# Three up-projections of the second feed-forward placed inside attention's tail, its second half's norm spread over ScalarE and GpSimd

**Profile.** How to read it: one execution, slowest core, us unless ns; L and a number is a source line. 1 busy time by engine, 2 the same in 40 slices (tenths; PEclk the granted TensorE clock), 3 DMA queues, 4 the chain that set the end, 5 groups by cost and what they waited for, 6 DMA issues and landing times.

```text
span 1707.8 us, 26800 instructions
## 1 busy us (share of the span) xinstructions
PE 1641.3 (96%) x9355; PEld 966.9 (57%) x9355; DVE 1254.5 (73%) x2407; ACT 1228.0 (72%) x1919; POOL 1131.9 (66%) x749
## 2 busy tenths in 40 slices
PE   4998999999999999999999999998999999999998
PEld 2565445555555555555555555554566566786565
DVE  7878667777777777777777777776787778877676
ACT  7866888888888888888888888884654443444432
POOL 1775778878878878878888888883763223662222
PEclk9998999999999999999999999999999999999999
DMA  8012777788788688788788787785001210001001
GB/s 293 1 50 62 124 132 143 129 153 161 126 152 162 126 151 160 130 153 162 126 153 153 125 145 146 130 141 99 1 2 59 64 42 1 1 2 30 27 10 50
DMA packets 580508, 174.05 MB, mean 102 GB/s; under 512 B 543243, under 2 KB 579350, under 8 KB 580246
## 3 DMA queue, kind: packets, MB, share of 16 engines
q1 hardware_dynamic: 580374, 172.33, 52.0%
HBM read 35.94 MB, written 2.10 MB: 22 GB/s over the span
## 4 chain that ended last, share of the span: by engine, by line
PE 78%; DVE 6%; ACT 2%; issue 1%; POOL 1%; SPq 0%; DMA 0%; DVEq 0%; POOLq 0%; ACTq 0%
PE banks L1913 24%; PE banks L1914 24%; PE banks L1915 24%; PE banks L1988 1%; PE banks L1989 1%; DVE X L1754 1%; DVE mo_h L1741 1%; PE banks L2025 1%; DVE nmax L1569 1%; PE banks L2026 1%; PE banks L1923 1%; PE banks L2080 1%; PE banks L2242 0%; DVE x L1270 0%; POOL Pl L761 0%
## 5 line engine op out<-in xcount | busy, mean ns | idle before, releaser
L761 POOL TENSOR_TENSOR Pl<-Pm,Ph 128x1024 f16<-128x1024 f32 x256 | 546.7, 2136 | 49.2 <-ACT Ph L1022 48.3
L1012 ACT ACTIVATE Pm<-banks,nbias,s_scale 128x1024 f32<-128x1024 f32 x256 | 308.1, 1204 | 124.6 <-DVE nbias L1571 124.6
L1569 DVE TENSOR_REDUCE nmax<-banks 128x1 f32<-128x1024 f32 x256 | 312.7, 1221 | 105.8 <-PE banks L1915 104.6
L1022 ACT ACTIVATE Ph<-Pm 128x1024 f16<-128x1024 f32 x256 | 268.4, 1048 | 1.3
L740 POOL TENSOR_TENSOR rp_b<-rp_s,rope 128x512 f32<-128x512 f32 x128 | 162.8, 1272 | 140.6 <-ACT rp_s L989 140.5
L1608 DVE SCALAR_TENSOR_TENSOR X<-banks,rinv,X 128x256 f32<-128x256 f32 x256 | 112.7, 479 | 156.7 <-PE banks L1915 156.7
L814 POOL TENSOR_TENSOR mT_lo<-mo_h,mT_hi 128x512 f16<-128x512 f32 x72 | 83.8, 1164 | 214.1 <-ACT mT_hi L1125 213.8
L1913 PE MATMUL banks<-QK_hi 128*128 128x512 f16 x512 | 196.1, 383 | 2.7 <-POOL QK_lo L747 1.9
L1913 PE MATMUL banks<-PT_hi,V_hi 128*128 128x512 f16 x512 | 194.8, 381 | 3.8 <-DMA PT_lo<-Pl 3.8
L1914 PE MATMUL banks<-QK_lo,QK_hi 128*128 128x512 f16 x512 | 194.8, 380 | 0.0
L1915 PE MATMUL banks<-PT_hi,V_lo 128*128 128x512 f16 x512 | 194.7, 380 | 0.0
(11 more groups left out here) (251 smaller groups left out, 4143.3 us busy)
## 6 DMA issues: line engine op xcount, KB each, us to landing
moe_raw<-in_L_ffn_W SPq DMA_DIRECT2D x72, 128.0 KB, 2.3
w_all<-in_L_attn_w_qkv SPq DMA_DIRECT2D x3, 2048.0 KB, 15.8
a_raw<-in_L_attn_w_qkv SPq DMA_DIRECT2D x24, 256.0 KB, 3.1
PT_hi<-Ph SPq DMA_TRANSPOSE x256, 3.4
PT_lo<-Pl SPq DMA_TRANSPOSE x256, 3.4
raw_gu<-in_L_ffn_w_gate_up SPq DMA_DIRECT2D x2, 1024.0 KB, 7.1
X<-in_L_attn_x SPq DMA_DIRECT2D x2, 1024.0 KB, 12.7
o_raw<-in_L_attn_w_out SPq DMA_DIRECT2D x8, 256.0 KB, 3.4
```

Of the source, the lines that this page charges most:

```text
L761: nc.gpsimd.tensor_tensor(Pl[:, z % 4, :], Pm[:, k, :], Ph[:, z % 4, :], ALU.subtract).then_inc(pl_done.sem, 1)
L1012: nc.scalar.activation(Pm[:, k, :], two_banks[z % 2][:], ACT.Exp, bias=nbias[:, z:z + 1], scale=s_scale[:], accum_out=rsum[:, z:z + 1]).th ...
L1022: nc.scalar.activation(Ph[:, z % 4, :], Pm[:, (base * SLOTS + z) % 3, :], copy).then_inc(ph_done.sem, 1)
L1569: nc.vector.tensor_reduce(nmax[:, z:z + 1], two_banks[z % 2][:], AX, ALU.max, negate=True).then_inc(max_done.sem, 1)
```

**Starting point.**

| what | value |
|---|---|
| time, median of 3 (lowest to highest) | 1708.14 us (1707.77 to 1708.39) |
| profiled execution: its own time, its span | 1709.58 us, 1707.8 us |
| TensorE busy in the span | 1641.3 us (96%) |
| VectorE, ScalarE, GpSimd busy | 1254.5, 1228.0, 1131.9 us |
| 1160 to 1180 us: TensorE busy, granted clock | 15.52 of 20 us, 1.00 |
| 1180 to 1200 us: TensorE busy, granted clock | 17.23 of 20 us, 0.91 |
| 1200 to 1220 us: TensorE busy, granted clock | 18.48 of 20 us, 1.00 |
| the second half's four normalisations on VectorE | 2.37 us from 1197.62 us |
| ScalarE's table load ahead of the first silu | 1.28 us from 1189.81 us |

**Task.**

```python
x = x + 0.5 * _L0_ffn_ref(_layernorm(x), L0_ffn_w_gate_up, L0_ffn_w_proj)
x = x + _L0_attn_ref(_layernorm(x), L0_attn_w_qkv, L0_attn_w_out)         # 16 heads of 128
x = x + 0.5 * _L0_ffn_ref(_layernorm(x), L0_ffn_w_gate_up, L0_ffn_w_proj) # the third layer
...
def _L0_ffn_ref(x, w_gate_up, w_proj):
    gate, up = jnp.split(x @ ternary_quant(w_gate_up).T, 2, axis=-1)       # 1024 each
    return rms_norm(jax.nn.silu(gate) * up) @ ternary_quant(w_proj).T
```

**Patch.** In step 3 of the tail TensorE runs `up(0)` and `up(1)`, ahead of part 12 of the products with V, and in step 8 `up(2)`, ahead of the output projection. ScalarE and VectorE take silus 0 and 1 and products 0 and 1 in step 4, silu 2 and product 2 in step 8. VectorE also takes low half 0 and product 3 in step 9, ahead of that step's additions to x. The second half's four normalisations go from VectorE (behind product 1) to ScalarE (behind the fifth square), with a shift `-mean * rstd` made on VectorE behind product 4; GpSimd's root goes from the beginning of the layer to behind its first two sums; the transposes go from behind `up(4)` to behind `up(6)`. In memory the tiles of Q and K take the place that those of the transposed probabilities had.

```diff
+    QK_hi = sb("QK_hi", [P, 2, 2, S], fp16)
+    QK_lo = sb("QK_lo", [P, 2, 2, S], fp16)
     PT_hi = sb("PT_hi", [P, 2, TT, HALF], fp16)
     PT_lo = sb("PT_lo", [P, 2, TT, HALF], fp16)
-    QK_hi = sb("QK_hi", [P, 2, 2, S], fp16)
-    QK_lo = sb("QK_lo", [P, 2, 2, S], fp16)
...
+    TAIL_UPS, TAIL_PRODUCTS = {3: (0, 1), 8: (2,)}, {4: (0, 1), 8: (2,)}
+    UPS_IN_TAIL, SILUS_IN_TAIL, PRODUCTS_IN_TAIL = 3, 3, 4
...
 # GpSimd, feed-forward
-                rsqrt_ln(0, l, 1)
+                if f == 0:
+                    rsqrt_ln(0, l, 1)
...
                     if ht:
                         sum_squares(s)
+                    if (f, s) == (1, 2):
+                        rsqrt_ln(0, l, 1)
...
 # ScalarE, feed-forward
-                    silu(s)
+                    if f == 0 or s >= SILUS_IN_TAIL:
+                        silu(f, s)
...
                         square(s - 1)
                     if f and s == 5:
+                        act.wait_ge(ffn_shift.sem, 1)
+                        for t in range(TPH, TT):
+                            nc.scalar.activation(XN[:, t, :], X[:, 0, t, :], ACT.Identity, bias=shift[:, 0, t:t + 1],
+                                                 scale=rstd[:, 0, t:t + 1]).then_inc(xn_ready.sem, 1)
+                    if f and s == 6:
                         ln_hi(0, l, 1)
...
 # ScalarE, tail
+                    if body == "tail" and s in TAIL_PRODUCTS:
+                        for k in TAIL_PRODUCTS[s]:
+                            silu(1, k)
...
 # VectorE, feed-forward
-                    product(s)
+                    if f == 0 or s >= PRODUCTS_IN_TAIL:
+                        ffn_product(f, s)
...
+                    if f and s == 4:
+                        tiles = slice(TPH, TT)
+                        dve.wait_ge(ln_rstd.sem, ln_rstd.at(0, NHALF * l + 2))
+                        nc.vector.scalar_tensor_tensor(shift[:, 0, tiles], mean[:, 0, tiles], -1.0, rstd[:, 0, tiles],
+                                                       ALU.mult, ALU.mult).then_inc(ffn_shift.sem, 1)
...
-                    if f and s == 1:
-                        ln_normalise(0, l, 1)
-                    if f and s == 5:
+                    if f and s == 6:
                         ln_lo(0, l, 1)
...
 # VectorE, tail
+                    if body == "tail" and s in TAIL_PRODUCTS:
+                        for k in TAIL_PRODUCTS[s]:
+                            ffn_product(1, k)
+                    if body == "tail" and s == TAIL - 1:
+                        ffn_lo(1, 0)
+                        ffn_product(1, 3)
...
 # TensorE, feed-forward
-                    up(s)
+                    if f == 0 or s >= UPS_IN_TAIL:
+                        up(f, l, s)
...
-                    if s == (4 if f else 3):
+                    if s == (6 if f else 3):
                         if f:
                             pe.wait_ge(x_added.sem, x_added.before(0, l))
                         transpose_x(0, l, 1)
...
 # TensorE, tail
                     part, d = pv_part(s)
+                    if body == "tail" and s in TAIL_UPS:
+                        pe.wait_ge(exp_done.sem, of(exp_done, SLOTS, -1))
+                        for k in TAIL_UPS[s]:
+                            up(1, 2, k)
                     if has_before(body) if d else has_slots(body):
                         times_v(part, d)
```

More of the change, by code:

```diff
@@ L256, in build_program @@
     place["at"] = phase0
+    QK_hi = sb("QK_hi", [P, 2, 2, S], fp16)
+    QK_lo = sb("QK_lo", [P, 2, 2, S], fp16)
+    assert hT_at <= place["at"]
     PT_hi = sb("PT_hi", [P, 2, TT, HALF], fp16)
     PT_lo = sb("PT_lo", [P, 2, TT, HALF], fp16)
-    QK_hi = sb("QK_hi", [P, 2, 2, S], fp16)
-    QK_lo = sb("QK_lo", [P, 2, 2, S], fp16)
     V_hi = sb("V_hi", [P, 2, TT, 2 * HD], fp16)
@@ L453, in build_program @@
         ln_shift = signal("ln_shift", NHALF)
+        ffn_shift = signal("ffn_shift", 1)
         xn_ready = signal("xn_ready", NLN * TT, stages=NLN)
@@ L917, in _, with silu @@
                                      copy).then_inc(setup_copied.sem, 1)
+            def silu(f, s):
+                act.wait_ge(gate_ready.sem, gate_ready.in_head(f, s + 1))
+                if s >= 2:
+                    act.wait_ge(h_ready.sem, h_ready.in_head(f, s - 1))
+                nc.scalar.activation(ff_s[:, s % 2, :], bank[2 * (s % 2)], ACT.Silu).then_inc(silu_done.sem, 1)
             def down_weights(i):
@@ L923, in ffn @@
             def ffn(f, l):
[L924 to L928, removed]
                 def hi(s):
@@ L1335, in _, with ffn_lo, ffn_product @@
             group_scale(2)
+            def ffn_lo(f, s):
+                dve.wait_ge(h_hi_done.sem, h_hi_done.in_head(f, s + 1))
+                at = (slice(None), s // FT % NHALF, s % FT, slice(None))
+                nc.vector.tensor_tensor(hT_lo[at], ff_h[:, s % 3, :], fl(hT_hi[at]), ALU.subtract).then_inc(h_lo_done.sem, 1)
+            def ffn_product(f, s):
+                dve.wait_ge(up_ready.sem, up_ready.in_head(f, s + 1))
+                dve.wait_ge(silu_done.sem, silu_done.in_head(f, s + 1))
+                if s >= 3:
+                    if (s - 3) % FT in POOL_LO[f][(s - 3) // FT]:
+                        dve.wait_ge(h_lo_pool.sem, lo_before_pool[f] + lo_by_pool(f, s - 3) + 1)
+                    else:
+                        dve.wait_ge(h_lo_done.sem, lo_before_vector[f] + lo_by_vector(f, s - 3) + 1)
+                nc.vector.tensor_tensor(ff_h[:, s % 3, :], bank[2 * (s % 2) + 1], ff_s[:, s % 2, :],
+                                        ALU.mult).then_inc(h_ready.sem, 1)
             def down_weights(i):
@@ L1414, in ffn @@
             def ffn(f, l):
[L1415 to L1430, removed]
                 def mean_squares(phase):
@@ L1461, in ffn @@
                         (mask, signed, quantised, difference)[s](2)
-                    if s and (s - 1) % FT not in POOL_LO[f][(s - 1) // FT]:
-                        lo(s - 1)
+                    if f and s == 4:
[3 more added lines that the diff above has]
+                                                       ALU.mult, ALU.mult).then_inc(ffn_shift.sem, 1)
+                    if s > f and (s - 1) % FT not in POOL_LO[f][(s - 1) // FT]:
+                        ffn_lo(f, s - 1)
                     if phase:
@@ L1514, in ffn @@
                         late_scales()
-                lo(NS - 1)
+                ffn_lo(f, NS - 1)
                 if f == 0:
@@ L1965, in x_ready, with up @@
                 pe.wait_ge(xT_done.sem, xT_done.at(b, l * LN_GROUPS + DC * (half + 1)))
+            def up(f, l, s):
+                phase, ht = s // FT, s % FT
+                b, half = PHASES[phase]
+                if ht == 0:
+                    x_ready(b, l, half)
+                if s >= 2:
+                    pe.wait_ge(h_ready.sem, h_ready.in_head(f, s - 1))
+                if (f, s) == (0, 4):
+                    pe.wait_ge(setup_copied.sem, 1 + N_GU_ACT)
+                    pe.wait_ge(setup_copied_v.sem, N_GU_V)
+                for o, sig in ((0, gate_ready), (FF, up_ready)):
+                    to = bank[2 * (s % 2) + (o > 0)]
+                    for c in range(DC):
+                        w = WguT[:, c, o + ht * P:o + (ht + 1) * P]
+                        nc.tensor.matmul(to, w, x16[:, b, c, half, 0, :], start=c == 0, stop=False)
+                        last = nc.tensor.matmul(to, w, x16[:, b, c, half, 1, :], start=False, stop=c == DC - 1)
+                    last.then_inc(sig.sem, 1)
             def ffn(f, l):
@@ L1970, in ffn @@
                     pe.wait_ge(setup_copied_v.sem, 1)
[L1971 to L1990, removed]
                 def squares(phase):
```

**Effect.** The kernel needs nearly the same time, 0.3% less.

The kernel with the change takes 1703.99 us (median of 13, 1702.47 to 1706.94), the one before 1708.39 us in the same comparison. The ratio is 0.997 with a 95% interval of 0.9963 to 0.9978, that is 5.1 us less (3.8 to 6.3, each times 1708.39); the two medians differ by 4.4 us.

A forecast was written before the change was run, and what follows sets the result against it. TensorE was taken to set the time: 3.1 + 1.7 + 1.5 = 6.3 us won, less about 0.3 overrun and about 1 lost behind, with a 0.78 us wait vanishing; in all about 6 us, giving 1702.2 us, range 1700.3 to 1705.0.

The forecast's parts named there:

- The holes and their filling: TensorE in attention's tail: three up-projections of 1.74 us fill idle waits of 3.1 and 1.5 us, overrunning by about 0.3 us.
- The slow stretch: TensorE behind the first wait: about nine matmul steps at 0.43 instead of 0.22 us, costing some 1.7 us, expected to go.
- What is given back: Behind the tail: late ScalarE normalisations bring waits for product four, transposes and second half's x; about 1 us lost.
- The wait for product 4: TensorE behind the tail: a wait of roughly 1.2 us for product four, as ScalarE's normalisations start late.
- The wait for the squares' sum: TensorE's 0.78 us wait for this sum should vanish, since GpSimd starts its sums earlier.
- The norm's move: Behind the tail: ScalarE's four normalisations start late, part of about 1 us lost.
- The strongest way to the slower side: Before the second half's up-projections: longer norm chain, several microseconds' wait, clock falls, kernel 1712 us; chance of slower 0.04.

**Why the prediction was right, and where it was off.**

**Main cause.** The change is 5.1 us faster (ratio 0.997, 0.9963 to 0.9978) because TensorE does three up-projections in two holes of attention's tail in which it stood idle (3.1 and 1.5 us by the profile), and because the clock no longer falls behind the first hole. From the last product with V ahead of the first hole to the fourth up-projection it took 20.35 us before and takes 13.49 us now, 6.86 us less. Of that, 1.69 us are the clock: the twelve matmuls behind the hole took 4.09 us and take 2.40 us. The rest is the 5.35 us that the three took behind the tail, less 0.17 us by which the first two overrun their hole; the third costs nothing, as the output projection starts 1.88 us behind the last product with V in both kernels. Then 1.77 us are given back up to the twelfth up-projection, so that the whole stretch, from that product with V to the twelfth up-projection, is 5.09 us shorter (35.55 against 40.64).

**The holes and their filling: right, a little small.** The prediction counted idle time, 3.1 + 1.7 + 1.5 us less 0.3, and came to 6.0 us for the holes and the slow matmuls together; measured were 6.9. Counting the work displaced is better: the matmuls that leave the path (5.35 us with their small gaps) less the overrun. A wait that the profile gives begins only at the modelled end of the last matmul and is shorter than the distance between starts.

**The slow stretch as a cost of the hole: right.** In the kernel before, with the sixteen matmuls of the first two up-projections run once more, uselessly, in the first hole, the ratio was 0.9985 (0.9976 to 0.9994); the granted clock between 1180 and 1200 us was 1.00 instead of 0.91, and the stretch lost 1.58 us, against 1.7 less 0.2 expected. A rival, that the landing of the transposed probabilities slows the matmuls, falls with that: they land there as before. The two spacings, 0.43 and 0.22 us for 512 columns, are 1.2 and 2.4 GHz. The Trainium skill (TensorE: Matmul & The Clock Gate, Part 1) gives 1.2 GHz for the idle and 2.4 GHz for the busy state of the clock, and the trace agrees.

**What is given back: the term that was mis-sized.** The prediction put the loss behind the tail at about 1 us, in waits of 1.2 us for product 4 (the fifth, which frees banks for the seventh up-projection), 0.9 us for the transposes and 0.8 us for the second half's x, less those of before. From the fourth to the ninth up-projection it was 2.8 us (13.98 against 11.17). The wait for product 4 is 1.87 us instead of the 1.2 forecast, and from the up-projection ahead of the transposes to the one behind them it took 4.02 us (1196.43 to 1200.45), where it was 2.61, since ScalarE began the four normalisations only at 1197.72 and takes 2.08 us for them. They stand behind the fifth square, which itself waits for product 4. The wait for the squares' sum vanished as forecast, and with the smaller gaps around it gave 1.0 us back. So 0.9 us more was won than forecast, and about 1.5 us more given back (1.77 against 1 less the 0.78 of the squares' sum); that the errors point opposite ways is luck, and brings the total, 5.1 us against about 6, nearer than its parts.

Part of the lateness of product 4 stands in the trace of the change. VectorE's first low half, ahead of product 3 and the last additions, took 1.27 us beside a sum on GpSimd (VectorE's row, then GpSimd's):

```profile
1190.39 1.27 DVE L1356 TENSOR_TENSOR hT_lo<-ff_h,hT_hi 128x512 fp32r<-128x512 f32 x1
```

```profile
1189.84 1.27 POOL L707 TENSOR_TENSOR sq_sum<-sq_sum,ff_sq 128x512 f32<-128x512 f32 x1 [14.21 <-ACT ff_sq L948]
```

In the run with the up-projections in the tail, the norm on VectorE and GpSimd held until it was done, GpSimd stood idle there, the same low half took 0.67 us, and the variance behind the additions began 0.60 us sooner (17.79 instead of 18.39 us behind the last product with V). By estimate that is most of the 0.67 us by which the wait for product 4 exceeded its forecast; no run changes this alone.

**The norm's move: what the prediction did not weigh.** It treated the move of the normalisations to ScalarE as a price of the change, something that would come late. With that move and GpSimd's later root, but no up-projection in the tail, the ratio was 1.0001 (0.9992 to 1.001), so they are no gain by themselves. With the three up-projections in the tail, but the normalisations back on VectorE and the root first, it was 1.0004 (0.9996 to 1.0013): no gain either. TensorE then waits 7.7 us for product 4, which stands behind VectorE's four normalisations, and the granted clock falls to 0.76. More than half of that is contention: the normalisations took 5.29 us next to GpSimd's sums, and 1.38 us when GpSimd was held until they were done, which shortened the stretch by 3.37 us of the 6.35 us lost against the whole change. The ratio was then 0.9985 (0.9976 to 0.9994), so part of the gain stays even with the norm on VectorE.

The strongest way to the slower side that the prediction named was a longer norm chain over the shift and ScalarE, with several microseconds of waiting and a fall of the clock. With the change this did not come: the waits there were 1.87 us and less, and the granted clock stayed at 1.00. The fall came where the norm was left on VectorE, by another chain that the prediction did not name.

**Order on VectorE.** Product 3 (the fourth) ahead of the last additions is worth 1.0 us of the stretch: with it moved behind them, TensorE waited 3.2 us for it and the clock fell (0.63 us matmuls), but most was regained in shorter waits for the norm. By time alone (ratio to the kernel before 0.9981, 0.9972 to 0.9989) this could not be told from no effect. With two up-projections in the tail instead of three, and product 3 behind the additions, the ratio was 0.9988 (0.9979 to 0.9997); up to the fourth up-projection the third is worth 1.7 us (15.20 against 13.46).

Left open: how much of the 1.77 us given back another order behind the tail could win, and what GpSimd's later root alone is worth; neither was tried apart.

**What to carry to other kernels.**

Look for idle time of the bound engine at the seam of two layers, and for work of the next layer whose inputs are there already; price it by the work displaced, and add the slow matmuls behind the hole. Then follow the first thing that the moved work makes early: here the products and squares came early, GpSimd became busy next to VectorE's normalisations, and with these left there and GpSimd's order as it was the whole gain was gone; ScalarE took them over, and holding GpSimd back kept a part. When a change has two parts, each may be worth nothing alone.

**What the runs showed of the hardware.**

Some VectorE instructions on SBUF alone wait for a GpSimd instruction that runs at the same time: four normalisations of 128x256 took 1.38 us with GpSimd idle, 2.37 us beside one sum, and 5.29 us beside sums and subtractions without a pause, which is 1.32 us each, about the 1.26 to 1.36 us of one GpSimd instruction there. Size does not save it. In the whole change the shift of 128x4 took 1.23 us next to a sum, and the same instruction took 0.15 us, with GpSimd idle, in the run with product 3 moved behind the last additions. The products, with one input in PSUM, kept 0.67 to 0.69 us, and the statistics, with one input in SBUF, kept 0.43 us beside a sum (two at 1192.91 and 1193.76 us beside the sum from 1192.75 us). VectorE's timeline of the change:

```profile
1196.46 1.23 DVE L1482 SCALAR_TENSOR_TENSOR shift<-mean,rstd 128x4 f32<-128x4 f32 x1
1197.61 0.68 DVE L1356 TENSOR_TENSOR hT_lo<-ff_h,hT_hi 128x512 fp32r<-128x512 f32 x1
1198.21 0.68 DVE L1367 TENSOR_TENSOR ff_h<-banks,ff_s 128x512 f32<-128x512 f32 x1
```

GpSimd's and ScalarE's timelines of the same time: the sum beside the shift, and ScalarE's four normalisations, which take 2.08 us while GpSimd works on.

```profile
1196.40 1.26 POOL L707 TENSOR_TENSOR sq_sum<-sq_sum,ff_sq 128x512 f32<-128x512 f32 x1
1197.62 1.80 POOL L696 TENSOR_TENSOR hT_lo<-ff_h,hT_hi 128x512 fp32r<-128x512 f32 x1
```

```profile
1197.72 2.08 ACT L967 ACTIVATE XN<-X,shift,rstd 128x256 f32<-128x256 f32 x4 [0.17 <-DVE shift L1482]
```

The Trainium skill (GPSIMD Engine Reference, Specifications) says that GpSimd shares its SBUF interfaces with VectorE and that instructions in a two-port mode or with two SBUF inputs contend. The rows agree for those with two SBUF inputs, the shift (1.23 against 0.15 us) and the low half (1.27 against 0.67 us), and for the products and the statistics, which lost nothing. The normalisations (5.29 against 1.38 us) have one tensor in SBUF as input; whether they ran in a two-port mode no run here shows. The rows also show the other side: the subtraction of GpSimd at 1197.62 us, begun just behind VectorE's own at 1197.61 us, took 1.80 us, while VectorE's kept its 0.68 us; with the norm left on VectorE a subtraction of GpSimd took 1.32 us.
